# A fused attention and mixture-of-experts kernel: the waits of the first scores, the order of sends and loads on SyncE's queue, and where a normalised weight is made

## The chip, the cores and the metric

One core of one Trainium2 chip runs the whole program in one launch. The metric is the time of one execution on the device in microseconds (us); lower is better.

## The reference

`x` is 2 batches x 512 tokens x 128. Two layers follow each other, and each adds a mixture of experts to `x`. Cut to what matters:

```python
# layer 0, condition: causal attention, 16 heads of 8, over the words and one image key ahead of them
q, k_word, v_word = split(x @ c_attn_w + c_attn_b)
k = concat([cond @ uk_w.T + uk_b, k_word]); v = concat([cond @ uv_w.T + uv_b, v_word])
scores = q @ k.T / sqrt(8); scores = where(kj <= qi + 1, scores, -10000) + mask
a = softmax(scores) @ v @ c_proj_w + c_proj_b
# layer 0, experts: the two best of 8 by a @ expert_tokens.T, each a three-layer MLP with gelu, mean of both
x = x + experts0(a)
# layer 1, condition: a weight of its own for each batch, its rows normalised
w = scale * weight[:, :, :, 0] * cond[:, None, :]
w = w * rsqrt(sum(w * w, axis=2, keepdims=True) + 1e-8)          # 2 x 128 x 128
xc = einsum('boi,bil->bol', w, x)                                # first use of w
# layer 1, experts: top 2 of 8 with a capacity of 320 rows each, two-layer MLP, weighted by a softmax
x = x + experts1(xc)
```

## The kernel before

Engines run streams of their own and meet at semaphores. The stages are: a prologue, attention over 8 groups of 4 heads (batch 0 is groups 0 to 3, batch 1 groups 4 to 7), the experts of layer 0 in 23 blocks of 128 rows (`NB`; the first `LEAD` = 8 blocks are one for each expert), the condition of layer 1, and its 8 experts.

**Prologue.** TensorE (PE) transposes x and makes q and k of a batch as fp32 [128, 512] (`qkv_done`). VectorE (DVE) copies them out of PSUM with their bias (function `qkv(n)`; n = 0, 1 are q and k of batch 0, n = 2, 3 those of batch 1) and puts the image's key column into k (L1438 to L1442) ahead of `qkv(1)`. Each of the four is then cut into three bf16 parts: ScalarE (ACT) rounds the first part (L838), DVE takes the rest (`residue`, L1426), ACT rounds it (L840), DVE takes what is left (`last_part`, L1432). SyncE (SP) stores the parts to DRAM (`store_parts(b)`, L513, three stores for q and three for k), waits for them (`rows_stored`, L524), and loads them back in the layout of the scores: `load_rows(n)` has four loads for each group (L532, L533). GpSimd (POOL) writes constants, the mask (`place_mask`) and zeroes (`trim`). ACT fills constant rows of `qr` and `kr` (`fill_slots`).

Also in the prologue: the image's value is spread over `vimg_bd` (two DVE products L1452 and L1472 with `place`, PE matmuls L1017, DVE sums L1470 and L1479), the image's scores `simg` are made (PE L1027, DVE L1491), and so is the weight of layer 1 (`wc_sb`: DVE L1458 to L1463, ACT's square root L843, DVE L1482 to L1488, PE transposes L1033, DVE copy L1494).

**Attention.** One list, `schedule`, orders PE, ACT and DVE. For each group, the first half ("score") makes the scores with PE (L1052, and L1058 for the causal part), DVE takes the maxima over keys (L1568, L1574) and cuts them into parts (`maxima`), PE transposes these ("maxT", L1135), DVE copies them to `mrow` (L1585), and SP sends them into `qr` (`store_max`, L540). Two groups later the second half makes the scores again the other way round with the maximum in them (image scores L1071, which wait for `max_in`; others L1085, L1093), ACT takes the exponentials (L868, L874), and PE multiplies by v ("pv", L1106, L1110). The first two groups therefore have a first half alone. At fixed places of the list ACT and DVE also cut a tile of expert weights into two fp16 parts (`high_part` L848, `low_part` L1506); POOL loads these tiles into the four buffers of `w_ring` (L721).

Ahead of the whole list PE waits for everything in one place:

```python
            pe.wait_ge(v_ready, B)
            pe.wait_ge(simg_ready, 1)
            pe.wait_ge(wcT_ready, 1)
            pe.wait_ge(qkv_ready, 2 * B)
```

`score` itself waits for `qk_in[n]` (the four loads of its group) and for the mask. The reader of `wcT_sb` is the condition of layer 1, after all 23 blocks.

**Experts of layer 0.** In turn i PE makes the second layer of block i (L1227 or L1242), the first of block i + 2 (L1212) and the third of block i - 1 (L1263). DVE's turn i has `split_2(i)`, `result(i - 1)` (waits for an earlier result to be in DRAM), a copy of x, and `split_1(i + 2)` (L1699, L1701).

Of the kernel before, what the change touches and what calls it, by code (L numbers as in the profile page):

```python
# [5 lines left out]
ALU = mybir.AluOpType  # L6
# [8 lines left out]
P = 128  # L15
# [4 lines left out]
NG = H // G  # L20
# [93 lines left out]
def build(nc, x, cond, mask, attn_w, attn_b, proj_w, proj_b, uk_w, uk_b, uv_w, uv_b,  # L114
          et, W1, b1, W2, b2, W3, b3, l1w, gate_w, c_fc, fc_b, c_proj, pr_b, out):
    ctx = ExitStack()
    with ctx:
# [59 lines left out]
        wc_sb = sb("wc_sb", [P, B, P])  # L177
        wcT_sb = sb("wcT_sb", [P, B, P])
        iota_e = sb("iota_e", [P, R, E])
        base0 = sb("base0", [P, E])  # L180
# [37 lines left out]
        with ExitStack() as at:  # L218
# [11 lines left out]
            proj_sb = sb("proj_sb", [P, D], F32, at)  # L230
            nrm = sb("nrm", [P, B, 8], F32, at)
            turned = sb("turned", [P, P + HALF], BF16, at)
# [54 lines left out]
        def sems(names):  # L287
# [19 lines left out]
        masked = [sem(f"masked{b}") for b in range(B)]  # L307
        fill_ready, filled, trimmed, mask_stored, wqk_ready, own_ready = sems(
            "fill_ready filled trimmed mask_stored wqk_ready own_ready")

# [167 lines left out]
        def _(sp):  # L478
# [66 lines left out]
            rows_stored(0)  # L545
            load_rows(0)
            load_rows(1)
            store_parts(1)
            load_rows(2)
            load_rows(3)  # L550
            rows_stored(1)
            sp.wait_ge(trimmed, 2)
            for n in range(NG, groups):
                load_rows(n)
                store_max(n - NG)
            for n in range(groups - NG, groups):
                store_max(n)
# [58 lines left out]
        def _(pool):  # L616
# [94 lines left out]
            pool.wait_ge(mask_stored, 16)  # L711
            place_mask(0)
            pool.wait_ge(filled, 4)
            trim(1)
            place_mask(1)

            def load_weights(n):
# [6 lines left out]
            pool.wait_ge(qk_in[2], 64)  # L724
            for n in range(W_RING):
                load_weights(n)
# [81 lines left out]
        def _(act):  # L808
# [21 lines left out]
            fill_slots(qr, 1, 1)  # L830
            fill_slots(kr, 2, 1)

            for n in range(2 * B):
                b, i = divmod(n, 2)
                w = IMG + S if i else S
                src = k32[:, b, :] if i else q32[:, b, :]
                act.wait_ge(qkv_ready, n + 1)
                act.copy(part[:, n, 0, 0:w], src).then_inc(hi_ready, 1)  # L838
                act.wait_ge(mid_ready, n + 1)
                act.copy(part[:, n, 1, 0:w], res[:, i, 0:w]).then_inc(act_step, 1)  # L840

            act.wait_ge(var_ready, 1)
            act.activation(nrm[:, :, 2], nrm[:, :, 1], ACT.Sqrt).then_inc(sqrt_ready, 1)  # L843
# [136 lines left out]
        def _(pe):  # L980
# [3 lines left out]
            for b in range(B):  # L984
# [28 lines left out]
            pe.wait_ge(consts, 1)  # L1013
            for b in range(B):
                pe.wait_ge(vplace_ready, b + 1)
                for g in range(NG):
                    ins = mm(bank(3)[:, g * P:(g + 1) * P],  # L1017
                             hsel[:, g * G:(g + 1) * G, :].rearrange("p h c -> p (h c)"),
                             vplace[:, g * G:(g + 1) * G, :].rearrange("p h c -> p (h c)"),
                             start=True, stop=True)  # L1020
                ins.then_inc(vimg_done, 1)
            pe.wait_ge(kbd_ready, 1)
            for b in range(B):
                pe.wait_ge(qkv_ready, 2 * b + 1)
                for t in range(KC):
                    at_c = (b * KC + t) * H
                    ins = mm(bank(2)[:, at_c:at_c + H], q32[:, b, t * P:(t + 1) * P], kimg_bd[:, b, :],  # L1027
                             start=True, stop=True)
# [3 lines left out]
            for b in range(B):  # L1032
# [242 lines left out]
            for i in range(NB):  # L1275
                if i < LEAD:
                    second_fixed(i)
                else:
                    second_layer(i, of[i])
                if i + 2 < NB:  # L1280
                    if i + 2 == LEAD:
                        pe.wait_ge(tab_ready, 1)
                    if i + 2 >= LEAD:
                        of += table(mybir.EngineType.PE, 0, i + 2, 1)
                    first_layer(i + 2, of[i + 2])
                if i + 3 < NB:
# [103 lines left out]
        def _(dve):  # L1390
# [64 lines left out]
            qkv(3)  # L1455
            dve.wait_ge(cond_in, 48)
            for b in range(B):
                step(dve.scalar_tensor_tensor(out=wc_sb[:, b, :], in0=lw_sb, scalar=float(D) ** -0.5,  # L1458
                                              in1=cond_bc[:, b, :], op0=ALU.mult, op1=ALU.mult))
                step(dve.tensor_tensor_reduce(out=sq_sb, in0=wc_sb[:, b, :], in1=wc_sb[:, b, :], scale=1.0,  # L1460
                                              scalar=0.0, op0=ALU.mult, op1=ALU.add,
                                              accum_out=nrm[:, b, 0:1]))
            ts(nrm[:, :, 1], nrm[:, :, 0], 1e-8, None, ALU.add).then_inc(var_ready, 1)  # L1463
            for b in range(B):
# [3 lines left out]
                   ALU.add).then_inc(v_ready, 1)  # L1468
            dve.wait_ge(vimg_done, 1)
            tt(vimg_bd[:, 0], bank(3).rearrange("p (h c) -> p h c", c=32), onec, ALU.add  # L1470
               ).then_inc(vimg_ready, 1)
            ts(vplace, place, vimg[:, 1:2], None, ALU.mult).then_inc(vplace_ready, 1)  # L1472
            residue(2)

            last_part(2)
            residue(3)
            last_part(3)
            dve.wait_ge(vimg_done, 2)
            tt(vimg_bd[:, 1], bank(3).rearrange("p (h c) -> p h c", c=32), onec, ALU.add  # L1479
               ).then_inc(vimg_ready, 1)  # L1480
            dve.wait_ge(sqrt_ready, 1)
            step(dve.reciprocal(nrm[:, :, 3], nrm[:, :, 2]))  # L1482
            step(tt(nrm[:, :, 4], nrm[:, :, 3], nrm[:, :, 3], ALU.mult))
            step(tt(nrm[:, :, 5], nrm[:, :, 4], nrm[:, :, 1], ALU.mult))
            step(ts(nrm[:, :, 6], nrm[:, :, 5], -0.5, 1.5, ALU.mult, ALU.add))
            step(tt(nrm[:, :, 7], nrm[:, :, 6], nrm[:, :, 3], ALU.mult))
            for b in range(B):
                ins = ts(wc_sb[:, b, :], wc_sb[:, b, :], nrm[:, b, 7:8], None, ALU.mult)  # L1488
            ins.then_inc(wc_ready, 1)
            dve.wait_ge(simg_done, 1)  # L1490
            ts(simg[:, :, :, :].rearrange("p b t h -> p (b t h)"), bank(2)[:, 0:B * KC * H], -1.0, None, ALU.mult  # L1491
               ).then_inc(simg_ready, 1)
            dve.wait_ge(wcT_done, 1)
            copy(wcT_sb[:, :, :].rearrange("p b i -> p (b i)"), bank(3)[:, 0:B * P]).then_inc(wcT_ready, 1)  # L1494
            dve.wait_ge(simg_ready, 1)

            def low_part(n):
# [249 lines left out]
            for i in range(NB):  # L1747
# [227 lines left out]
```

## Time and profile before

| | |
|---|---|
| median of 3 runs | 371.51 us (367.05 to 371.9) |
| the profiled execution | 373.07 us |
| its span, first to last instruction | 371.3 us |
| mean granted clock of PE | 0.855 |
| busy: PE, DVE, ACT, POOL | 281.1, 263.1, 187.7, 134.9 us |

All durations below come from the one profiled execution; 1.77 us of it lie outside the span.

### The profile page before, as it was taken

What the parts mean: (1) busy time and instruction counts of PE and PEld (TensorE: products, weight loads), DVE (VectorE), ACT (ScalarE), POOL (GpSimd) and SP (SyncE); (2) the same over time, 40 slices, a digit from 0 to 9 for tenths busy, and PEclk for the clock granted to TensorE, in tenths of its full rate; (3) what the DMA queues carried; (4) which work ended last, traced back from release to release, by engine and by line L of the source; (5) the groups of instructions that cost most, each with busy time, mean ns of one, the idle gap of its engine ahead of it and who ended that gap; (6) DMA issues with size and microseconds to landing.
All of it is one profiled execution on the core that took longest, in us unless ns stands there. A gap on an engine that the chain in (4) does not pass through costs nothing.

```text
span 371.3 us, 8628 instructions
## 1 busy us (share of the span) xinstructions
PE 281.1 (76%) x3005; PEld 193.1 (52%) x3005; DVE 263.1 (71%) x689; ACT 187.7 (51%) x407; POOL 134.9 (36%) x191
## 2 busy tenths in 40 slices
PE   2947699888979976488999999999609193699700
PEld 2545354444435534488887666666409152488600
DVE  4687888778796786879876777777485785378403
ACT  7533068766777850466644444444563134357402
POOL 8820302112122148643543222222210476047760
PEclk9965569999999895599999999999855679599965
DMA  4169925643759523714882110100030011412114
GB/s 134 50 203 289 283 60 167 215 160 116 225 161 329 175 71 101 251 34 154 253 257 85 33 30 29 31 23 16 24 110 12 28 46 41 107 44 56 44 39 169
DMA packets 25563, 43.25 MB, mean 116 GB/s; under 512 B 4567, under 2 KB 16934, under 8 KB 25394
## 3 DMA queue, kind: packets, MB, share of 16 engines
q0 software_dynamic: 9072, 28.94, 24.1%
q1 hardware_dynamic: 16018, 13.43, 12.7%
q8 instruction: 26, 0.43, 0.5%
q10 hardware_dynamic: 432, 0.33, 0.4%
q14 instruction: 15, 0.12, 0.1%
HBM read 27.19 MB, written 15.40 MB: 115 GB/s over the span
## 4 chain that ended last, share of the span: by engine, by line
PE 44%; DVE 17%; POOL 11%; DMA 10%; issue 9%; ACT 7%; SPq 1%; ACTq 1%; POOLq 0%; DVEq 0%
PE pair L1242 9%; POOL y_rows L802 6%; POOL x_slots L746 4%; DMA y_rows<-y_sb,id_lead 4%; PE bank L1110 4%; PE bank L1263 3%; PE pair L1212 3%; DVE mA L1574 2%; PE bank L1085 2%; PE bank L1106 2%; PE pair L1052 2%; ACT p_ring L874 2%; PE bank L1252 2%; DMA back<-y_rows 2%; PE bank L1093 2%
## 5 line engine op out<-in xcount | busy, mean ns | idle before, releaser
L721 POOL DMA_DIRECT2D w_ring<-in_L_ffn_W_dram x24 | 18.0, 753 | 102.6 <-DVE w_sb L1506 86.9
L893 ACT ACTIVATE h<-pair,cols 128x128 f32<-128x128 f32 x108 | 30.8, 374 | 41.4 <-PE pair L1212 33.3
L874 ACT ACTIVATE p_ring<-bank 128x512 f32<-128x512 f32 x80 | 43.8, 599 | 15.4 <-PE bank L1093 15.0
L746 POOL DMA_INDIRECT x_slots<-sent,slot x32 | 35.6, 1112 | 31.6 <-DVE slot L1828 19.4
L786 POOL DMA_INDIRECT y_rows<-y_sb,id_now x19 | 20.5, 1077 | 58.1 <-DVE y_sb L1722 33.0
L1242 PE MATMUL pair<-w_sb,h 128*128 x180 | 41.3, 379 | 0.0
L1574 DVE TENSOR_REDUCE mA<-pair 128x2 f32<-128x768 f32 (+1 forms) x32 | 34.2, 1085 | 8.1 <-PE pair L1058 8.1
L1506 DVE SCALAR_TENSOR_TENSOR w_sb<-w_ring,w_sb 128x1024 f16<-128x1024 f32 x24 | 29.2, 1217 | 0.2 <-ACT w_sb L848 0.2
L893 ACT ACTIVATE h<-bank,cols 128x128 f32<-128x128 f32 x76 | 21.8, 368 | 14.1 <-PE bank L1227 6.8
L1242 PEld LDWEIGHTS pair<-w_sb,h 128*128 128x128 f16 x180 | 17.6, 98 | 17.9
L1052 PE MATMUL pair<-kr,qr 51*128 51x128 bf16 (+3 forms) x128 | 23.6, 348 | 4.1 <-DVE mA L1574 2.6
L1085 PE MATMUL bank<-qr,kr 54*128 54x512 bf16 (+3 forms) x128 | 23.9, 319 | 3.4 <-ACT p_ring L874 2.7
L848 ACT ACTIVATE w_sb<-w_ring 128x1024 f16<-128x1024 f32 x24 | 25.4, 1064 | 1.5 <-PE bank L1110 0.7
L1263 PE MATMUL bank<-w_sb,h 128*128 (+1 forms) x276 | 20.2, 223 | 3.1 <-DVE h L1711 3.0
L1110 PE MATMUL bank<-p_ring,v_sb 128*9 128x512 f32 (+3 forms) x256 | 21.7, 434 | 0.2 <-ACT p_ring L874 0.2
L1212 PE MATMUL pair<-xgT,w_sb 128*128 128x128 f16 x276 | 19.6, 220 | 2.6 <-issue 1.9
L1058 PE MATMUL pair<-causal_a,turned 64*128 64x128 bf16 x256 | 21.2, 246 | 0.0
L1368 PE MATMUL bank<-w_sb,hT 128*128 128x128 f16 (+1 forms) x288 | 19.0, 224 | 2.0 <-DVE hT L1879 2.0
L1212 PEld LDWEIGHTS pair<-xgT,w_sb 128*128 (+1 forms) x276 | 17.2, 99 | 6.3 <-issue 3.1
L1699 DVE TENSOR_SCALAR h<-h 128x512 f16<-128x512 f32 x23 | 10.2, 441 | 13.5 <-ACT h L893 13.5
L1368 PEld LDWEIGHTS bank<-w_sb,hT 128*128 128x128 f16 (+1 forms) x288 | 17.5, 104 | 3.9 <-DVE hT L1879 2.5
L1263 PEld LDWEIGHTS bank<-w_sb,h 128*128 128x128 f16 x276 | 17.0, 100 | 4.5 <-issue 4.3
(314 smaller groups left out, 648.2 us busy)
## 6 DMA issues: line engine op xcount, KB each, us to landing
w_ring<-in_L_ffn_W_dram POOLq DMA_DIRECT2D x24, 512.0 KB, 4.9
x_slots<-w_sb POOLq DMA_DIRECT2D x8, 516.0 KB, 5.1
fc_sb<-in_L_ffn_c_fc_dram POOLq DMA_DIRECT2D x4, 512.0 KB, 5.3
cp_sb<-in_L_ffn_c_proj_dram POOLq DMA_DIRECT2D x4, 512.0 KB, 6.4
back<-y_rows SPq DMA_DIRECT2D x8, 256.0 KB, 3.4
kr<-k_rows SPq DMA_DIRECT2D x16, 108.0 KB, 3.0
qr<-q_rows SPq DMA_DIRECT2D x16, 96.0 KB, 2.8
x_slots<-w_sb POOLq DMA_DIRECT2D x1, 1290.0 KB, 8.1
```

The lines of the kernel that those rows point to most:

```text
L746: pool.indirect_dma_start(dst, bass.IndirectOffsetOnAxis(ap=slots[:, k, b, r:r + 1], axis=0), row.bitcast(F16) if dst is x0_d else row, No ...
L874: act.activation(p_ring[:, w % P_RING, 0:width], bank(4 + v % 3)[:, 0:width], ACT.Exp).then_inc(exp_done, 1)
L893: ins = act.activation(to[:, c * P:(c + 1) * P], got[:, c * P:(c + 1) * P], ACT.Gelu, bias=cols[:, bass.ds(e * HC + (bias_row + c), 1)], s ...
L1052: mm(to[:, i, at:at + n_keys], qr[rows, n, pr, t * P:(t + 1) * P], kr[rows, n, pr, IMG:IMG + n_keys], start=True, stop=False, tile_positio ...
L1085: mm(bank(4 + (v + i) % 3)[:, at:at + S - kc * P], kr[rows, n, j // 2, IMG + kc * P:IMG + (kc + 1) * P], qr[rows, n, j // 2, kc * P:], sta ...
L1110: ins = mm(bank(7)[32 * j:32 * j + HD + 1, kc * P:], v_sb[:, b, kc, g * G + j, :], p_ring[:, p_index(n, k) % P_RING, at:at + S - kc * P], ...
L1212: ins = mm(bank(1 + s)[:, m * P:(m + 1) * P], w1_all[wq][:, bass.ds(e * HID + m * P, P)], xgT[:, s, xq, :], start=(n == 0), stop=(n == len ...
L1242: ins = mm(bank(3), h1[:, s, hq, k * P:(k + 1) * P], w2_all[wq][:, bass.ds(e * (HC * HID) + k * HID, HID)], start=(k == 0 and n == 0), sto ...
L1263: ins = mm(bank(5)[:, 0:D], h2[:, s, hq, k * P:(k + 1) * P], w3_sb[k][wq][:, bass.ds(e * P, P)], start=(k == 0 and n == 0), stop=(k == HC ...
L1368: ins = mm(bank(4 + e % 2)[0:k, t * P:t * P + D], hT[:, e % 2, hq, c, t * P:t * P + k], cp16[wq][:, e, c * D:(c + 1) * D], start=(c == 0 a ...
L1506: dve.scalar_tensor_tensor(out=lo, in0=w_ring[n % W_RING][:, :], scalar=W_UP, in1=hi, op0=ALU.mult, op1=ALU.subtract).then_inc(w_lo, 1)
L1574: dve.tensor_reduce(mA[:, b, t, at_head:at_head + 2], got[:, :, 0:n_keys], AX_X, ALU.max).then_inc(a_used, 1)
```

## The change

The scores no longer wait for `simg`, `vimg_bd` and `wcT_sb`; these waits stand ahead of the first image scores, or, for `wcT_ready`, behind the last block of layer 0's experts. PE's image matmuls go ahead of k's, and the image spread is split around `simg`. The second product with `place` and the making of `wc_sb` go to POOL, its squares to ACT; its normalisation and transposes go into turns 5 to 7 of layer 0's experts. ACT fills `kr` of batch 1 later. On SP's queue the maxima of group n are sent behind the loads of group n + 2, and POOL's first four weight tiles wait for later groups' rows. `nrm` moves out of the attention's buffers. Cut (two new semaphores and some renaming left out):

```diff
@@ SP
-            load_rows(0)
-            load_rows(1)
+            for n in range(3):
+                load_rows(n)
             store_parts(1)
-            load_rows(2)
+            store_max(0)
             load_rows(3)
+            store_max(1)
             rows_stored(1)
             sp.wait_ge(trimmed, 2)
             for n in range(NG, groups):
                 load_rows(n)
-                store_max(n - NG)
-            for n in range(groups - NG, groups):
+                store_max(n - 2)
+            for n in range(groups - 2, groups):
                 store_max(n)
@@ POOL
             place_mask(0)
+            pool.wait_ge(vimg_done, 1)
+            pool.wait_ge(trimmed, 1)
+            pool.tensor_scalar(vplace, place, vimg[:, 1:2], None, ALU.mult).then_inc(vplace_ready, 1)
             pool.wait_ge(filled, 4)
+            pool.wait_ge(vplace_ready, 2)
             trim(1)
             place_mask(1)
+            pool.wait_ge(cond_in, 48)
+            pool.wait_ge(trimmed, 2)
+            for b in range(B):
+                step(pool.tensor_tensor(wc_sb[:, b, :], lw_sb, cond_bc[:, b, :], ALU.mult))
+                pool.tensor_scalar(wc_sb[:, b, :], wc_sb[:, b, :], float(D) ** -0.5, None, ALU.mult
+                                   ).then_inc(wc_made, 1)
+            pool.wait_ge(squared, B)
+            pool.tensor_scalar(nrm[:, :, 1], nrm[:, :, 0], 1e-8, None, ALU.add).then_inc(var_ready, 1)
 ...
             pool.wait_ge(qk_in[2], 64)
-            for n in range(W_RING):
+            load_weights(0)
+            pool.wait_ge(qk_in[3], 64)
+            load_weights(1)
+            pool.wait_ge(qk_in[NG], 64)
+            for n in range(2, W_RING):
                 load_weights(n)
@@ ACT
             fill_slots(qr, 1, 1)
-            fill_slots(kr, 2, 1)
             for n in range(2 * B):
+                if n == 2:
+                    fill_slots(kr, 2, 1)
 ...
+            for b in range(B):
+                act.wait_ge(wc_made, b + 1)
+                act.activation(sq_sb, wc_sb[:, b, :], ACT.Square, accum_out=nrm[:, b, 0:1]).then_inc(squared, 1)
+                act.wait_ge(squared, b + 1)
             act.wait_ge(var_ready, 1)
@@ PE
             mm(bank(4), wqk[:, 0, :], xT[:, 0, :], start=True, stop=True).then_inc(qkv_done, 1)
-            mm(bank(5), wqk[:, 1, :], xT[:, 0, :], start=True, stop=True).then_inc(qkv_done, 1)
             pe.wait_ge(cols_ready, 1)
 ... (image matmuls, img_done)
+            mm(bank(5), wqk[:, 1, :], xT[:, 0, :], start=True, stop=True).then_inc(qkv_done, 1)
 ...
+            spread_vimg(0)          # L1017, now into bank 5
 ... (simg matmuls L1027, now into bank 4)
-            pe.wait_ge(wc_ready, 1)
-            pe.wait_ge(vimg_ready, B)
-            for b in range(B):
-                ins = tr(bank(3)[:, b * P:(b + 1) * P], wc_sb[:, b, :], ident[:, :])
-            ins.then_inc(wcT_done, 1)
+            spread_vimg(1)          # into bank 6
             pe.wait_ge(v_ready, B)
-            pe.wait_ge(simg_ready, 1)
-            pe.wait_ge(wcT_ready, 1)
-            pe.wait_ge(qkv_ready, 2 * B)
 ...
                 if kind == "s":
+                    if arg == [0, 0]:
+                        pe.wait_ge(simg_ready, 1)
+                        pe.wait_ge(vimg_ready, B)
+                        pe.wait_ge(qkv_ready, 2 * B)
 ...
                 if i >= LEAD:
                     transpose_z(i)
+                if i == LEAD - 2:
+                    pe.wait_ge(wc_ready, 1)
+                    for b in range(B):
+                        ins = tr(bank(6)[:, b * P:(b + 1) * P], wc_sb[:, b, :], ident[:, :])
+                    ins.then_inc(wcT_done, 1)
             third_layer(NB - 1, of[NB - 1])
+            pe.wait_ge(wcT_ready, 1)
@@ DVE, behind qkv(3)
-            (L1456 to L1463: wc_sb, its squares, + 1e-8)
+            dve.wait_ge(misc_in, 48)
             (L1466: v_sb, unchanged)
-            (L1470, L1472: vimg_bd of batch 0; vplace of batch 1)
+            spread_copy(0)          # L1470
             residue(2)
             last_part(2)
+            dve.wait_ge(simg_done, 1)
+            (L1491: simg, from bank 4)
             residue(3)
             last_part(3)
-            (L1479 vimg_bd of batch 1; L1481 to L1488 norm; L1491 simg; L1494 wcT_sb)
+            spread_copy(1)          # L1479
@@ DVE, experts of layer 0, behind split_1(i + 2)
+                if i == LEAD - 3:
+                    scale_wc()      # L1481 to L1488
+                if i == LEAD - 1:
+                    copy_wcT()      # L1494
```

## Rows read from the trace of the kernel before

**Rows 1.** Chain of waits, 15 to 33 us: start, duration, what ran
```profile
15.46 0.75 DVE k L1417
...
32.62 0.29 PE pair L1052 x2
```
**Rows 2.** Timeline of DVE, prologue to first maxima
```profile
14.22 1.21 DVE L1442 TENSOR_SCALAR k<-kimg,parity 128x2 f32<-128x2 f32 x2
...
19.83 0.75 DVE L1432 TENSOR_TENSOR part<-res,part 128x576 bf16<-128x576 f32 x1
...
31.98 0.42 DVE L1494 COPY wcT_sb<-pair 128x256 f32<-128x256 f32 x1 [0.58 <-PE pair L1033]
33.55 2.01 DVE L1568 TENSOR_REDUCE mA<-pair 128x4 f32<-128x512 f32 x2 [1.14 <-PE pair L1058]
```
**Rows 3.** Timeline of SP's queue: start, duration, line, transfer, count
```profile
18.59 2.38 SPq L513 DMA_DIRECT2D k_rows<-part  x3
24.16 0.34 SPq L532 DMA_DIRECT2D qr<-q_rows  x1
...
25.49 0.43 SPq L533 DMA_DIRECT2D kr<-k_rows  x1
...
43.72 1.67 SPq L540 DMA_DIRECT2D qr<-mrow  x2
...
52.69 1.46 SPq L540 DMA_DIRECT2D qr<-mrow  x2
```
**Rows 4.** Transfers issued at 20.5, then at 25.4: KB, us to landing
```profile
k_rows<-part SPq DMA_DIRECT2D x1, 432.0 KB, 3.5
...
kr<-k_rows SPq DMA_DIRECT2D x1, 108.0 KB, 2.8
```
**Rows 5.** Timeline of PE: image scores, first image scores, first scores of group 3
```profile
26.75 3.43 PE L1027 MATMUL pair<-kimg_bd,q 128*128 128x16 f32 x16
...
47.09 0.64 PE L1071 MATMUL bank<-qr,kr 128*64 128x512 bf16 x2
...
57.21 0.23 PE L1052 MATMUL pair<-kr,qr 51*128 51x128 bf16 x2
```
**Rows 6.** Timeline of POOL: two products of the mask's parts
```profile
12.24 1.15 POOL L687 TENSOR_TENSOR mres<-mask_sb,mpart 2x512 f32<-2x512 f32 x1
...
14.13 1.14 POOL L689 TENSOR_TENSOR mpart<-mres,mpart 2x512 bf16<-2x512 f32 x1
```
**Rows 7.** Timeline of ACT: the fill of batch 1's keys, the third tile's rounding
```profile
10.59 2.20 ACT L816 ACTIVATE kr<-fill 128x2304 f32<-128x2304 f32 x1
...
64.21 1.06 ACT L848 ACTIVATE w_sb<-w_ring 128x1024 f16<-128x1024 f32 x1
```
**Rows 8.** Weight tiles issued from 39.0 to 39.9: KB, median us to landing
```profile
w_ring<-in_L_ffn_W_dram POOLq DMA_DIRECT2D x2, 512.0 KB, 8.3
```
**Rows 9.** Timeline of DVE: the weight's normalisation in the prologue
```profile
29.72 0.17 DVE L1482 RECIPROCAL nrm<-nrm 128x2 f32<-128x2 f32 x1 [0.16 <-ACT nrm L843]
...
30.72 0.48 DVE L1488 TENSOR_SCALAR wc_sb<-wc_sb,nrm 128x128 f32<-128x128 f32 x2
```
**Rows 10.** Timeline of PE: the transposes of `wc_sb`
```profile
31.26 0.69 PE L1033 MATMUL pair<-ident,wc_sb 128*128 128x128 f32 x2 [1.08 <-DVE wc_sb L1488]
```
**Rows 11.** Timeline of DVE in layer 0's experts: the start of its turn 6
```profile
193.15 0.44 DVE L1709 TENSOR_SCALAR h<-h 128x512 f16<-128x512 f32 x1
```
**Rows 12.** Timeline of PE in layer 0's experts: the start of its turn 7
```profile
194.11 2.84 PE L1227 MATMUL bank<-h,w_sb 128*128 128x128 f16 x48
```
**Rows 13.** Stretches: PE, PEld, DVE, ACT, POOL busy, granted clock, DMA share, GB/s
```profile
200.00:250.00 50.00, 50.00 (x467) 33.95 (x466) 38.67 (x101) 25.15 (x88) 12.32 (x13) 1.00 0.11 32
```
**Rows 14.** The same view at PE's clock changes
```profile
22.00:24.00 2.00, 0.00 (x0) 0.00 (x0) 1.93 (x7) 0.00 (x0) 0.00 (x0) 0.50 0.57 200
...
50.00:52.00 2.00, 2.00 (x22) 1.33 (x18) 1.88 (x5) 1.46 (x3) 0.00 (x0) 0.50 0.04 8
52.00:54.00 2.00, 2.00 (x28) 1.10 (x26) 1.75 (x3) 2.00 (x4) 0.00 (x0) 0.96 0.00 0
```

More of the change, by code:

```diff
@@ L178, in build @@
         wcT_sb = sb("wcT_sb", [P, B, P])
+        nrm = sb("nrm", [P, B, 8])
         iota_e = sb("iota_e", [P, R, E])
@@ L230, in build @@
             proj_sb = sb("proj_sb", [P, D], F32, at)
-            nrm = sb("nrm", [P, B, 8], F32, at)
             turned = sb("turned", [P, P + HALF], BF16, at)
@@ L307, in build @@
         masked = [sem(f"masked{b}") for b in range(B)]
-        fill_ready, filled, trimmed, mask_stored, wqk_ready, own_ready = sems(
-            "fill_ready filled trimmed mask_stored wqk_ready own_ready")
+        fill_ready, filled, trimmed, mask_stored, wqk_ready, own_ready, wc_made, squared = sems(
+            "fill_ready filled trimmed mask_stored wqk_ready own_ready wc_made squared")
         a_done, a_used, m_parts, s_done, exp_done, pv_done, o_ready, cnt_ready, slot_ready, tab_ready = sems(
@@ L1013, in _, with spread_vimg @@
             pe.wait_ge(consts, 1)
-            for b in range(B):
+            def spread_vimg(b):
                 pe.wait_ge(vplace_ready, b + 1)
+                pe.wait_ge(qkv_ready, b + 2)
                 for g in range(NG):
-                    ins = mm(bank(3)[:, g * P:(g + 1) * P],
+                    ins = mm(bank(5 + b)[:, g * P:(g + 1) * P],
                              hsel[:, g * G:(g + 1) * G, :].rearrange("p h c -> p (h c)"),
@@ L1026, in _ @@
                     at_c = (b * KC + t) * H
-                    ins = mm(bank(2)[:, at_c:at_c + H], q32[:, b, t * P:(t + 1) * P], kimg_bd[:, b, :],
+                    ins = mm(bank(4)[:, at_c:at_c + H], q32[:, b, t * P:(t + 1) * P], kimg_bd[:, b, :],
                              start=True, stop=True)
             ins.then_inc(simg_done, 1)
-            pe.wait_ge(wc_ready, 1)
-            pe.wait_ge(vimg_ready, B)
-            for b in range(B):
-                ins = tr(bank(3)[:, b * P:(b + 1) * P], wc_sb[:, b, :], ident[:, :])
-            ins.then_inc(wcT_done, 1)
+            spread_vimg(1)
             pe.wait_ge(v_ready, B)
-            pe.wait_ge(simg_ready, 1)
-            pe.wait_ge(wcT_ready, 1)
-            pe.wait_ge(qkv_ready, 2 * B)
             def score(n, t, pair):
@@ L1455, in _ @@
             qkv(3)
[L1456 to L1463, printed above, removed]
+            dve.wait_ge(misc_in, 48)
             for b in range(B):
@@ L1468, in _, with spread_copy @@
                    ALU.add).then_inc(v_ready, 1)
[L1469 to L1472, printed above, removed]
+            def spread_copy(b):
+                dve.wait_ge(vimg_done, b + 1)
+                tt(vimg_bd[:, b], bank(5 + b).rearrange("p (h c) -> p h c", c=32), onec, ALU.add
+                   ).then_inc(vimg_ready, 1)
@@ L1473, in _ @@
+            spread_copy(0)
             residue(2)
             last_part(2)
+            dve.wait_ge(simg_done, 1)
+            ts(simg[:, :, :, :].rearrange("p b t h -> p (b t h)"), bank(4)[:, 0:B * KC * H], -1.0, None, ALU.mult
+               ).then_inc(simg_ready, 1)
             residue(3)
             last_part(3)
[L1478 to L1494, printed above, removed]
-            dve.wait_ge(simg_ready, 1)
+            spread_copy(1)
+            dve.wait_ge(simg_ready, 1)
+            def scale_wc():
+                dve.wait_ge(sqrt_ready, 1)
+                step(dve.reciprocal(nrm[:, :, 3], nrm[:, :, 2]))
+                step(tt(nrm[:, :, 4], nrm[:, :, 3], nrm[:, :, 3], ALU.mult))
+                step(tt(nrm[:, :, 5], nrm[:, :, 4], nrm[:, :, 1], ALU.mult))
+                step(ts(nrm[:, :, 6], nrm[:, :, 5], -0.5, 1.5, ALU.mult, ALU.add))
+                step(tt(nrm[:, :, 7], nrm[:, :, 6], nrm[:, :, 3], ALU.mult))
+                for b in range(B):
+                    ins = ts(wc_sb[:, b, :], wc_sb[:, b, :], nrm[:, b, 7:8], None, ALU.mult)
+                ins.then_inc(wc_ready, 1)
@@ L1497, in low_part, with copy_wcT @@
+            def copy_wcT():
+                dve.wait_ge(wcT_done, 1)
+                copy(wcT_sb[:, :, :].rearrange("p b i -> p (b i)"), bank(6)[:, 0:B * P]).then_inc(wcT_ready, 1)
             def low_part(n):
```

## The prediction

> **What bounds the kernel now.** I read the page for the stages, then the chain of waits from the start to the first scores [rows 1], and then the timeline of each engine and of SP's queue against it. The first score starts at 32.62 us. DVE's copy of the transposed weight, the last thing that PE waits for in its list of four, ends at 31.98 + 0.42 = 32.40 [rows 2]. That copy is for layer 1. What the score itself needs is the rows of group 0: SP issues the last of their four loads at 25.49 [rows 3], and such a load lands 2.8 us after its issue [rows 4], at 28.3. So PE stands 32.6 - 28.3 = 4.3 us for results that the first scores don't read. From the first scores on PE, DVE and ACT follow one list, and POOL's tiles and SP's sends hang on that list, so a start that comes earlier moves all of attention with it; nothing in it has a time of its own. The rows themselves hang on a second chain: the last store of batch 0's k parts is issued when `last_part(1)` is done, 19.83 + 0.75 = 20.58 [rows 2], takes 3.5 us [rows 4], and the loads begin at 24.16 [rows 3].
>
> **Part 1: the waits leave (gain 4.3 us).** With the loads where they are now, the first score starts at 28.3 and not 32.6. What is late next is PE itself and DVE. PE has now the second spread (4 matmuls) and the 16 matmuls of `simg`, 3.43 us at half clock [rows 5], ahead of the scores; in the new order they begin as soon as `vplace` is there, about 17.7, and `qkv(2)`, about 18.3, are ready, and end at about 22. The second spread waits for POOL's product, at about 19 + 1.2 = 20.2, and ends by 24.2 even at half clock. DVE must be free when the first maxima are due, 33.55 - 32.62 = 0.9 us behind the first score [rows 1, 2].
>
> **Part 2: the rows come earlier (gain 1.7 us).** The image's matmuls go ahead of k's, which frees the DVE chain that builds k. Today `qkv(1)` starts at 15.46 [rows 1], behind the two tiny products L1442, which take 1.21 us from 14.22 [rows 2]. These ran while POOL's L689 ran, 14.13 to 15.27 [rows 6]; the first of the two ended as it ended. In the new order the image's result comes at 11.3 + 0.65 = 11.95; DVE takes it when `qkv(0)` is done at 12.17, and the two products fall at about 12.6, beside L687, 12.24 to 13.39 [rows 6]. They end at about 13.7. PE's k matmul ends at 11.95 + 1.7 = 13.65, so both are ready together and `qkv(1)` starts at about 13.8: 1.68 us earlier. The five DVE steps from there to `last_part(1)` stay in their order, and ACT, whose fill of 2.20 us [rows 7] now stands behind batch 0's parts, is not late for any of them. The last store goes at 20.58 - 1.68 = 18.9, has landed at 22.45, and the last load of group 0, which follows the first by 25.49 - 24.16 = 1.33 us [rows 3], lands at 22.5 + 1.33 + 2.8 = 26.6. The first score starts at about 26.7, which is 5.9 us before 32.62. Bounds of this part: 0, if the two products wait for L689 again, and 2.0, if they needn't wait at all and only PE's matmul sets the time.
>
> The trace shows one thing that speaks against moving work to POOL: a DVE product of two columns took over 1 us for as long as a POOL product ran [rows 2, 6]. The Trainium skill (SBUF — State Buffer, the engine side of its two sides) calls the port pair that DVE and GpSimd share an exclusive lock, held for a whole instruction, and counts products by a scalar and sums of two SBUF inputs on DVE among those that contend. The trace agrees in that pair of rows. By that rule POOL's five new products would stop DVE's b = 1 steps now and then.
>
> What I make of it goes by the rows: POOL's new product of 512 columns is nearest to L687 and L689, 1.15 us each, and the four of 128 columns to a quarter to a third of that, 0.3 to 0.4; together 2.5 us from 19 to 24 us, in which DVE works on batch 1. If each microsecond of them stopped DVE, it would be free at 26.3 + 2.5 = 28.8 in place of 26.3 (I add the DVE steps up from 13.8: four of `qkv(0..1)`'s batch to 18.9, `qkv(3)`, v and the spread to 21.4, then `residue(2)` to `spread_copy(1)` with two waits of 0.65 for ACT to 26.3). It is wanted at 26.7 + 0.9 = 27.6. So between 0 and 1.2 us of this could show, and I take 0, as many of DVE's steps there read PSUM, or wait for ACT anyway. ACT fills 2.20 us between the batches (17.9 to 20.1) and is still ahead of `residue(2)` at 21.4.
>
> **Part 3: SP's and POOL's queues (0 us, at most 2.2).** Every DMA that moves: SP issues three groups' loads (12 of 0.47, to 28.1), six stores (to 31.5), then stands at `store_max(0)` until `mrow` is copied. Today that is sent at 43.72 [rows 3], so at 37.8 then. No send is gained by the new order as such: today's loads were all issued by 38.2, ahead of the copy. Behind it now lie the loads of group 3, 39.5 to 41.3, landing by 44.2; group 3's first score, 57.21 today [rows 5], is due at 51.3. Group 4's loads go behind `store_max(1)` (52.69 today [rows 3], 46.8 then), land at about 52.3, and are due at 61.5. POOL's weight tiles 2 and 3 wait for these. Tile 2 is issued at about 52.3; at the longest landing seen, 8.3 us [rows 8], it is there at 60.6, and ACT wants it at 64.21 - 5.9 = 58.3 [rows 7]. The 8.3 us are from a moment with four tiles and rows in flight together, and two tiles fly here, so I take nearer 5 us, and 0; the bound is 2.2 us. Tile 1, issued at 44.2, has until 53.2.
>
> **Part 4: the weight of layer 1 among the experts (cost 1.0 us).** The squares on ACT and POOL's product lie in ACT's idle time between 25 and 41 us. The normalisation is 1.5 us of DVE, 29.72 to 31.20 [rows 9]. It lands in DVE's turn 5 behind `split_1(7)`, so it starts when turn 6 starts today, 193.15 [rows 11], and ends at 194.7. PE, at the end of its turn 6, today goes straight on at 194.11 [rows 12]; now it waits there until 194.75, and the two transposes, 0.69 us at half clock [rows 10], take about 0.35. PE starts turn 7 at 195.1: 1.0 us late. From here on PE has no idle time at all, 50.00 of 50 us [rows 13], so the microsecond is not recovered. Bounds: 0.35 (the transposes alone, if DVE is early) and 1.6. The copy to `wcT_sb` (0.42) has DVE's idle time, 38.67 of 50 us busy [rows 13], as its cover.
>
> **The sum.** -4.3 - 1.6 (parts 1 and 2, with 0.1 us from the landing to the matmul) + 0 + 1.0 = -4.9 us. Against the profiled execution that is 373.07 - 4.9 = 368.2; it lies 1.56 above the median, to which the same gain is applied: 371.51 - 4.9 = **366.6 us**, 1.3% less.
>
> **Rivals.**
> A. PE's clock gives more. It was at half (1.2 of 2.4 GHz) from before 22 us, when PE had no work [rows 14], and came back at 52.1, when PE had been without a pause since 47.1. Where it stays up longer or comes back sooner, the 5 us from 47.1 to 52.1, all PE, halve (2.5), and some 1.5 us of DVE's waits for PE in the two groups ahead go: 362.6. For it: the prologue's matmuls now lie closer together, up to about 22, and pauses get shorter. Against: PE still stands from about 24 to 26.7.
> B. The rows don't come earlier: L1442 is caught by POOL's product again, or the stores queue. Then only 4.3 - 1.0 is gained: 368.2.
> C. Something late eats a part: weight tile 2 (2.2 us) or DVE not free (1.2): 367.8 to 370.
> D. Slower. PE's clock stays at half when the second half of the scores begins. The place is the stretch behind 46 us. Today's 52.1 to 62 would hold some 9 us of PE work at full clock, which at half take 9 more: 366.6 + 9 = 375.6. It decides if the exponentials or the weight tiles let PE pause in those first 6 us, in which it has no pause today [rows 14]. One more such stretch makes it over 2%, 384.
> E. The change doesn't do what it says: the rows, with DMA crowded, land at 32 anyway. Nothing in the trace is in their way at 22 us, 366.6 + 5.9 = 372.5.
>
> **How the numbers follow.** The forecast (gain between 3.5 and 7) has 0.52, A 0.20, B 0.10, C 0.11, D 0.05, E 0.02. The likeliest case gives 366.6. The range reaches from A, 362.2, to C and the worst of the bounds, 370: outside are D, E and the far end of A, some 0.15. Two per cent, 7.4 us, is about what a measurement of this kernel can tell from no change; the three runs before alone lie 1.3% apart. Over 2% faster means under 364.1: A and a little of the forecast, 0.24. Over 2% slower, above 378.9, is the far end of D alone: 0.03. The rest, 0.73, is within.
>
> **What the new profile would show.** Right: the first L1052 at 26 to 27.5 us; L1442 short or ending by 13.8; the first load on SP's queue near 22.5; the image scores L1071 near 41.2; no idle time of ACT before L848 at its third tile; a PE pause of about 0.6 us before the L1033 transposes at about 189 us, with the span behind it as before. Wrong: a first score at 28 or later (B), PE or L1568 waiting in the first group for DVE (part 2), a granted clock of 1.00 well ahead of 46 us (A) or still 0.50 past 50 (D), ACT idle on `w_ring` (C), or a pause above 1.6 us at the transposes (part 4).

## The result, and the profile after

| | before | changed |
|---|---|---|
| median of 20 runs each | 371.12 us | 367.42 us |
| lowest to highest | 367.05 to 372.95 | 363.74 to 369.42 |
| the profiled execution's span | 371.3 us | 366.8 us |
| PE's mean granted clock in it | 0.855 | 0.858 |

The ratio is 0.9906, 95% interval 0.988 to 0.9932: the change saves 0.7 to 1.2%, 2.5 to 4.5 us. The forecast was 366.6 us, 1.3% less, added up from a gain of 4.9 us.

The chain of waits of the changed kernel around the first scores (start, duration, what ran; L1071 is what L1052 was):

```profile
21.81 1.89 PE bank L1042 x8
23.70 4.20 issue
27.90 0.29 PE pair L1071 x2
```

The first score starts at 27.90 in place of 32.62 [rows 1], 4.72 us earlier. PE is idle 4.20 us ahead of it and waits for rows, as SP's queue shows; the second row is the last of group 0's four loads, the others are the first load and the first two sends of maxima:

```profile
22.79 0.34 SPq L532 DMA_DIRECT2D qr<-q_rows  x1
...
24.13 0.43 SPq L533 DMA_DIRECT2D kr<-k_rows  x1
...
39.00 1.66 SPq L540 DMA_DIRECT2D qr<-mrow  x2
...
47.97 1.47 SPq L540 DMA_DIRECT2D qr<-mrow  x2
```

The transfers view, for those issued at 19.6 (the last store) and at 24.13, gives the microseconds to landing:

```profile
k_rows<-part SPq DMA_DIRECT2D x1, 432.0 KB, 3.1
...
kr<-k_rows SPq DMA_DIRECT2D x1, 108.0 KB, 3.7
```

24.13 + 3.7 is 27.8: the load that took 2.8 us [rows 4] now takes 3.7. DVE's timeline (idle before an instruction and its releaser in brackets) shows where the chain ahead of the loads comes from:

```profile
12.59 0.98 DVE L1471 TENSOR_SCALAR k<-kimg,parity 128x2 f32<-128x2 f32 x2
13.90 0.75 DVE L1446 TENSOR_SCALAR k<-bank,cols 128x512 f32<-128x512 f32 x1 [0.34 <-PE bank L1025]
14.57 1.28 DVE L1455 TENSOR_TENSOR res<-q,part 128x512 f32<-128x512 f32 x1
...
18.88 0.75 DVE L1461 TENSOR_TENSOR part<-res,part 128x576 bf16<-128x576 f32 x1
...
26.44 0.68 DVE L1494 TENSOR_TENSOR vimg_bd<-bank,early 128x512 f32<-128x512 f32 x1
28.83 2.01 DVE L1596 TENSOR_REDUCE mA<-pair 128x4 f32<-128x512 f32 x2 [1.72 <-PE pair L1077]
```

`qkv(1)` starts at 13.90, 1.56 us earlier than before [rows 1], but `last_part(1)` at 18.88, only 0.95 earlier than its 19.83 [rows 2]. POOL explains it:

```profile
14.16 1.15 POOL L690 TENSOR_TENSOR mpart<-mres,mpart 2x512 bf16<-2x512 f32 x1
...
19.64 1.58 POOL L716 TENSOR_SCALAR early<-early,vimg 128x512 f32<-128x512 f32 x1 [0.59 <-PE bank L1042]
...
22.39 1.19 POOL L697 DMA_DIRECT2D kr<-mask_parts  x2
...
24.46 0.91 POOL L725 TENSOR_SCALAR wc_sb<-wc_sb 128x128 f32<-128x128 f32 x1
```

The second sum of the mask, L690, runs from 14.16 to 15.31, and DVE's residue beside it lasts 1.28 us, where 0.68 is its time alone. The third row is batch 1's mask, sent just ahead of the loads.

The rest of attention keeps most of the lead. PE's timeline for the image scores of groups 0 and 1 and, in the experts, the end of turn 6 with the transposes that were moved there:

```profile
42.37 0.64 PE L1090 MATMUL bank<-qr,kr 128*64 128x512 bf16 x2
...
53.08 0.41 PE L1090 MATMUL bank<-qr,kr 128*64 128x512 bf16 x2
...
187.83 0.27 PE L1216 MATMUL pair<-identh,xg 128*128 128x128 f16 x2
...
189.21 0.44 PE L1320 MATMUL bank<-ident,wc_sb 128*128 128x128 f32 x2 [0.42 <-DVE wc_sb L1517]
189.48 2.84 PE L1250 MATMUL bank<-h,w_sb 128*128 128x128 f16 x48
...
202.14 0.61 PE L1275 MATMUL bank<-ident,z 128*128 128x128 f32 x4
```

42.37 against 47.09 [rows 5] is the same 4.72 us. From the first row of turn 6's end shown here to the second block's transposes is 202.14 - 187.83 = 14.31 us; before, the same two (L1193 and L1252) are 206.77 - 193.29 = 13.48 apart. The moved weight costs 0.83 us. The rows before:

```profile
193.29 0.27 PE L1193 MATMUL pair<-identh,xg 128*128 128x128 f16 x2
...
206.77 0.61 PE L1252 MATMUL bank<-ident,z 128*128 128x128 f32 x4
```

4.72 - 0.83 = 3.9 us, within the interval of the timed runs. The profiled spans differ by 4.5; the rest is in the experts, where DVE's wait for a result to be in DRAM (L1722, now L1750) was 1.42 us and is 0.32.

Everything that the change touches lies ahead of the first matmul of layer 1's condition, so its start gathers all gains and losses. Before, and in the changed kernel:

```profile
278.54 2.08 PE L1307 MATMUL pair<-wcT_sb,x_sb 128*128 128x128 f32 x8 [9.09 <-DVE x_sb L1789]
...
273.94 2.05 PE L1336 MATMUL pair<-wcT_sb,x_sb 128*128 128x128 f32 x8 [9.15 <-DVE x_sb L1821]
```

It is 4.60 us earlier. The experiments below give this place too, as "layer 1".

### The profile page after: what moved, and what is told of

Same layout as the page of the kernel before. It is cut to its first block, busy times and chain, and to the rows that moved or that the text cites. A ratio compares the mean times of both kernels' runs of the same rounds, so it can differ in the third digit from the quotient of the medians.

```text
span 366.8 us, 8637 instructions
## 1 busy us (share of the span) xinstructions
PE 279.3 (76%) x3005; PEld 191.7 (52%) x3005; DVE 261.1 (71%) x681; ACT 188.1 (51%) x411; POOL 140.3 (38%) x197
## 4 chain that ended last, share of the span: by engine, by line
PE 46%; DVE 14%; POOL 11%; DMA 10%; issue 10%; ACT 6%; SPq 1%; ACTq 1%; POOLq 0%; DVEq 0%
PE pair L1265 10%; POOL y_rows L819 6%; POOL x_slots L763 4%; DMA y_rows<-y_sb,id_lead 4%; PE bank L1129 4%; PE bank L1286 3%; PE pair L1235 3%; DVE mA L1602 3%; PE bank L1104 2%; PE pair L1071 2%; PE bank L1125 2%; DMA back<-y_rows 2%; ACT p_ring L896 2%; PE bank L1275 2%; PE bank L1112 2%
## 5 line engine op out<-in xcount | busy, mean ns | idle before, releaser
L915 ACT ACTIVATE h<-pair,cols 128x128 f32<-128x128 f32 x108 | 30.7, 375 | 40.6 <-PE pair L1235 32.8
L1071 PE MATMUL pair<-kr,qr 51*128 51x128 bf16 (+3 forms) x128 | 23.7, 350 | 7.7 <-issue 4.2
L870 ACT ACTIVATE w_sb<-w_ring 128x1024 f16<-128x1024 f32 x24 | 25.4, 1064 | 1.7 <-DMA w_ring<-in_L_ffn_W_dram 1.0
L1596 DVE TENSOR_REDUCE mA<-pair 128x4 f32<-128x512 f32 (+1 forms) x16 | 15.3, 956 | 6.3 <-PE pair L1077 6.2
```

Of the source, the lines that this page charges most:

```text
L915: ins = act.activation(to[:, c * P:(c + 1) * P], got[:, c * P:(c + 1) * P], ACT.Gelu, bias=cols[:, bass.ds(e * HC + (bias_row + c), 1)], s ...
L1071: mm(to[:, i, at:at + n_keys], qr[rows, n, pr, t * P:(t + 1) * P], kr[rows, n, pr, IMG:IMG + n_keys], start=True, stop=False, tile_positio ...
```

## The experiments

The ratio of each is to the kernel before. The runs of one kernel spread by some 4 to 6 us, so where an effect is under 2 us the time doesn't tell it, and the place of an event in the one profiled execution has to. The changed kernel was run again as a base:

> The changed kernel itself, the base for the others of this set. The gain is said to lie at the first score (27.9 against 32.6 us) less what the weight of layer 1 costs among the experts (0.85 us): about 367 us and a first score at 27.9 again. The rival that PE's clock makes the difference expects the first score's place to vary little while the time moves by more than 2 us against the kernel before.

It took 367.57 us, ratio 0.9919 (0.9879 to 0.996), first score 28.01. Its span was 364.6, 2.2 us under that of the first profile, with the first score 0.1 us later and layer 1 at 274.70, 0.76 us later. So what made this execution short lies behind that place, in code that no experiment edits. One stretch there, first profile, then this one (PE, PEld, DVE, ACT, POOL busy, granted clock, DMA share, GB/s):

```profile
274.00:284.00 10.00, 9.91 (x49) 9.82 (x49) 4.70 (x30) 3.90 (x8) 0.00 (x0) 0.54 0.01 2
...
274.00:284.00 10.00, 7.04 (x49) 6.97 (x49) 7.16 (x44) 4.32 (x8) 0.00 (x0) 0.81 0.05 19
```

The same 49 matmuls took 9.91 us at a mean granted clock of 0.54 and 7.04 us at 0.81. From layer 1 to the end of the span it is 92.9 us in the first profile, 89.9 in this one, and 88.4 to 93.3 over all profiles here. That is most of the spread of single executions. Ahead of layer 1 the two profiles of one kernel lie 0.76 us apart, which is the measure for the small effects below.

**The weight's wait put back.**

```diff
@@ PE, ahead of the first scores (and gone from turns 6 and 7)
+            pe.wait_ge(wc_ready, 1)
+            for b in range(B):
+                ins = tr(bank(3)[:, b * P:(b + 1) * P], wc_sb[:, b, :], ident[:, :])
+            ins.then_inc(wcT_done, 1)
             pe.wait_ge(v_ready, B)
+            pe.wait_ge(wcT_ready, 1)
@@ DVE, behind spread_copy(1)
+            scale_wc()
+            copy_wcT()
```

> Everything of the change stays, but the weight's normalisation, its transposes and its copy stand ahead of the first scores again (DVE behind the second image spread, PE transposes into bank 3, PE waits for the copy). If this wait was what held the scores: ACT's square root ends at 29.3, normalisation 1.5, transposes 0.7, copy 0.4, so the first score at about 32.2, 4.3 us later than in the changed kernel, and the 0.85 us pause among the experts is gone: +3.5 us, near 371, as the kernel before. If the earlier rows or the new queue order made the gain, the time stays near 367.5.

370.53 us, ratio 0.9988 (0.9957 to 1.0019), no different from the kernel before. PE's timeline:

```profile
32.17 0.29 PE L1076 MATMUL pair<-kr,qr 51*128 51x128 bf16 x2 [0.56 <-issue]
...
46.64 0.64 PE L1095 MATMUL bank<-qr,kr 128*64 128x512 bf16 x2
```

The first score is back at 32.17, as expected, with everything else of the change in place, and layer 1 starts at 278.79. The wait for layer 1's weight is what held the scores: 4.3 us. The 0.45 us that are left against the kernel before are not the rows' (group 0's last load lands at 27.6 here, and PE is idle for 8.50 us ahead of the transposes): DVE's normalisation ends 0.33 us earlier, and `simg` no longer stands between it and the copy.

**The image's matmuls behind k's again.**

```diff
             mm(bank(4), ...).then_inc(qkv_done, 1)
+            mm(bank(5), wqk[:, 1, :], xT[:, 0, :], start=True, stop=True).then_inc(qkv_done, 1)
             pe.wait_ge(cols_ready, 1)
 ...
-            mm(bank(5), wqk[:, 1, :], xT[:, 0, :], start=True, stop=True).then_inc(qkv_done, 1)
```

> The changed kernel with PE's k matmul of batch 0 ahead of the image's matmuls again. By the account of the two traces the DVE chain starts 1.0 to 1.6 us later again: the last store of batch 0's k parts near 20.6 and not 19.6, first score near 29, time +1.0 us. If the chain isn't what sets the rows (DMA throughput instead), the first score stays at 27.9.

First score 28.70, 0.7 to 0.8 us later than in the two profiles of the changed kernel; 368.53 us, ratio 0.9892 (0.9853 to 0.993), which can't tell it from the changed kernel. The order of PE's matmuls is worth 0.75 us of start in these profiles, under half of the 1.7 that the prediction gave it. At layer 1 nothing of it is seen: 274.05, between the two profiles of the changed kernel.

**The old order of the queues.**

```diff
@@ SP
-            for n in range(3):
-                load_rows(n)
+            load_rows(0)
+            load_rows(1)
             store_parts(1)
-            store_max(0)
+            load_rows(2)
             load_rows(3)
-            store_max(1)
 ...  (store_max(n - NG) in the loop)
@@ POOL
-            load_weights(0)
-            pool.wait_ge(qk_in[3], 64)
-            load_weights(1)
-            pool.wait_ge(qk_in[NG], 64)
-            for n in range(2, W_RING):
+            for n in range(W_RING):
                 load_weights(n)
```

> The changed kernel with the order of SP's loads and sends as before (two groups, stores, two groups, the rest; maxima of group n behind the loads of group n + 4) and all four weight tiles ahead once group 2's rows are in. The prediction gave the new order nothing: the same first score and the same time within 0.5 us. The rival that sending maxima ahead of loads is worth something expects the first image scores (L1090) and the time 1 us or more later; the rival that holding back rows and tiles cost something expects it 0.5 to 1 us earlier.

371.94 us, ratio 1.0028 (0.9996 to 1.006), layer 1 at 279.48: the whole gain is gone. The first two rows are of PE's timeline, the others of the chain of waits:

```profile
27.87 0.29 PE L1066 MATMUL pair<-kr,qr 51*128 51x128 bf16 x2 [5.49 <-issue]
...
46.90 0.64 PE L1085 MATMUL bank<-qr,kr 128*64 128x512 bf16 x2 [4.49 <-DMA qr<-mrow]
...
38.97 0.91 SPq L540
39.92 6.84 DMA qr<-mrow
```

The first score starts at 27.87, as early as ever, and PE then stands 4.49 us ahead of the first image scores: two transfers of 6 KB, sent at 38.97, are in only at 46.76, the last 6.84 us after its issue. POOL and the stretches tell what they stand among:

```profile
36.86 3.00 POOL L733 DMA_DIRECT2D w_ring<-in_L_ffn_W_dram  x4 [9.20 <-DMA kr<-k_rows]
...
36.00:40.00 4.00, 2.48 (x24) 1.13 (x18) 3.31 (x7) 0.00 (x0) 3.00 (x4) 0.50 1.00 249
40.00:44.00 4.00, 1.67 (x20) 0.83 (x18) 3.42 (x6) 0.00 (x0) 0.00 (x0) 0.50 0.87 287
```

Four tiles (2 MB) and the rows of groups 3 and 4 were issued just ahead, and the DMA share is 1.00 and 0.87; from 38.9 to 46.8 us POOL's queue still moves 1.99 MB. In the changed kernel the share is 0.23 and 0.39:

```profile
36.00:40.00 4.00, 2.48 (x24) 1.14 (x20) 3.29 (x7) 0.00 (x0) 0.00 (x0) 0.50 0.23 84
40.00:44.00 4.00, 3.27 (x36) 1.70 (x36) 3.45 (x6) 0.81 (x2) 0.00 (x0) 0.50 0.39 110
```

This refuted what the prediction said of the queues. The next two runs took the halves apart.

**Tiles early, and sends late, each alone.**

```diff
@@ tiles early: POOL's four tiles together, SP's order stays new
@@ sends late: SP's order as before, POOL's waits stay new
```

> The changed kernel with POOL's four weight tiles issued together once group 2's rows are in (near 33 us); SP's order stays new. In the kernel with both queues old the first maxima took 6.84 us to land and the first image scores stood 4.5 us for them. If the weight tiles alone held them up, the maxima, sent at 39, land some 5 us later and the image scores start 1 to 4 us after 42.4. If the rows of groups 3 and 4 did, the image scores start at 42.4 as in the changed kernel, and the time is its own.

> The other half: SP's order as before (rows of groups 3 and 4 ahead of the first maxima), POOL's tiles wait for the rows of groups 2, 3 and 4 as in the changed kernel. Those rows are now early, so the tiles follow within 3 us of each other from 37 us on. If tiles in flight delay the maxima, this kernel stands for them too, 2 to 4.5 us at the first image scores, and is 2 to 4 us slower than the changed one; if only the order on SP's queue mattered it would also be slow; if neither, 42.4 and no loss. Together with the run before it this tells whether both halves of the new order are needed.

Their first image scores (tiles early, then sends late):

```profile
42.73 0.64 PE L1086 MATMUL bank<-qr,kr 128*64 128x512 bf16 x2 [0.49 <-DMA qr<-mrow]
...
43.84 0.64 PE L1089 MATMUL bank<-qr,kr 128*64 128x512 bf16 x2 [1.41 <-DMA qr<-mrow]
```

They took 367.22 us (0.9917, 0.9887 to 0.9947) and 368.03 us (0.9941, 0.9908 to 0.9974). PE's pause is 0.5 us with tiles early, 1.4 with the sends late, and 4.5 with both: neither half alone makes the loss. The tiles by themselves, issued from 32.8, are about half in by 38.9 (0.97 MB of POOL's queue are still moved after it), and the last of the two sends takes 2.85 us. With the rows of groups 3 and 4 ahead of them nearly all of the 2 MB is still to come when the maxima are sent. The second kernel is no clean half, as its tiles follow the rows from 37.35 on; its send takes 3.76 us. By layer 1 it has lost more than its pause: 276.26 against 273.94, while tiles early is at 273.50.

**The new order alone in the kernel before.**

> The kernel before with nothing but the new order of SP's loads and sends and POOL's waits for its tiles. In the kernel before the maxima of group 0 are sent at 43.7 us, when the rows and tiles issued from 31 to 40 are almost in, and the first image scores stand for nothing; so the order alone gives 0 (first score 32.6, image scores 47.1, ratio 1.00), and its 4 us in the changed kernel come only together with the earlier start. The rival, that the order is worth some us in any case, expects a ratio of 0.99 or less.

371.42 us, ratio 1.0011 (0.9972 to 1.0051), first score 32.61, first image scores 47.06, as expected, and layer 1 at 278.16. So the order is worth nothing that shows while the scores start at 32.6, and 4 us once they start at 27.9.

**Two losses in the rows' chain, and one among the experts.** First, batch 1's mask rows go behind the first weight tile:

```diff
             trim(1)
-            place_mask(1)
 ...
             load_weights(0)
+            place_mask(1)
```

> The changed kernel with batch 1's mask rows (two small DMAs by POOL at 22.4 and 23.0 us) placed behind the first weight tile, at about 33. In the changed kernel the last load of group 0 landed 3.7 us after its issue and not 2.8 as before. If the mask's DMAs beside the loads are the cause, it lands in about 2.9 and the first score starts at 27.1, 0.8 earlier; if group 1's and 2's loads behind it or the last stores are, the first score stays at 27.9.

First score 27.07. Group 0's last load, issued at 24.04 (transfers view):

```profile
kr<-k_rows SPq DMA_DIRECT2D x1, 108.0 KB, 2.9
```

That is the expected 2.9 in place of 3.7: two small transfers of another queue cost the load 0.8 us. With the mask beside it the same load took 3.8 us in the second profile of the changed kernel and 3.5 with the weight put back, so the size is 0.6 to 0.9. 367.14 us, ratio 0.9896 (0.9837 to 0.9955), layer 1 at 273.40. Second, POOL makes the mask's parts ahead of its last constants (L658 to L661 in that kernel, and a wait for `consts` in front of the zeroing):

> The changed kernel with POOL's four steps on the mask (two casts, two sums) ahead of its last constants, at about 8 to 11.7 us. In the changed kernel DVE's first residue took 1.28 us in place of 0.68 while POOL's second sum ran (14.16 to 15.31), and the two tiny products 0.98 us. If POOL's sums held DVE up, the residue takes 0.68 again, the two products 0.3 to 0.4, the last store of batch 0's k parts goes 0.6 us earlier, and the first score starts at about 27.3. If DVE's slow steps have another cause, they stay as they are.

```profile
12.59 0.47 DVE L1471 TENSOR_SCALAR k<-kimg,parity 128x2 f32<-128x2 f32 x2
13.43 0.75 DVE L1446 TENSOR_SCALAR k<-bank,cols 128x512 f32<-128x512 f32 x1 [0.37 <-PE bank L1025]
14.10 0.68 DVE L1455 TENSOR_TENSOR res<-q,part 128x512 f32<-128x512 f32 x1
```

The residue takes 0.68 again and the tiny products 0.47. First score 27.23; 367.6 us, ratio 0.9931 (0.9894 to 0.9969). Not all of the earlier start is the sum's: PE's matmul for k took 1.54 us here and 2.02 in the changed kernel, and `qkv(1)` started 0.47 us earlier by that. Layer 1 starts at 274.55, no earlier. In both kernels the third group's image scores stood for their maxima, 0.76 and 0.57 us (0.34 in the second profile of the changed kernel, not at all in the first). Third, the transposes one turn later:

```diff
-                if i == LEAD - 2:
+                if i == LEAD - 1:
                     pe.wait_ge(wc_ready, 1)
 ...
-                if i == LEAD - 1:
+                if i == LEAD:
                     copy_wcT()
```

> The changed kernel with PE's transposes of the layer 1 weight, and DVE's copy of them, one turn of the experts' loop later (turns 7 and 8 in place of 6 and 7). In the changed kernel PE stood 0.42 us for the normalised weight and the two transposes took 0.44. If that pause is a loss of its own, it is gone and the time is 0.4 us less; if PE only waits for DVE elsewhere in its place, nothing changes. 0.4 us is below what the timed runs tell; the trace's idle time before the transposes and the start of PE's next second layer decide.

The idle time of 0.42 us ahead of the transposes is gone, and DVE's copy now delays PE later by some of it: from turn 6's end to the second block's transposes it takes 202.20 - 188.25 = 13.95 us, against 14.31 and, before, 13.48. So 0.36 of the 0.83 us come back on this stretch, which neither the timed runs (367.66 us, 0.9928, 0.9898 to 0.9957) nor the start of layer 1 (273.89) resolve.

**Together.** The three in one kernel, and that kernel with the tiles in pairs:

> The changed kernel with the mask's sums first, batch 1's mask rows behind the first weight tile, and the transposes one turn later. If the three losses are separate (0.6 to 0.7, 0.8 and 0.4 us), the first score starts at about 26.4 and the time is 1.5 to 2 us below the changed kernel's. The rival is that a later wait takes it back: the third group's image scores stood 0.6 to 0.8 us for their maxima in the two kernels that started earlier.

> As e10, and the weight tiles two at a time: 0 and 1 once group 2's rows are in (about 32), 2 and 3 once group 3's are (about 44), none in the burst of three at 53. If that burst is what holds up the third group's maxima, the 0.6 to 0.8 us stand before the third image scores goes and the time is that much below e10; the first image scores, with 1 MB in flight until about 38, may wait up to 0.5 us.

The first has the lowest median here, of 6 runs: 365.52 us, ratio 0.9859 (0.982 to 0.9899), first score 26.25, 1.65 us ahead of the changed kernel's, image scores at 40.72. The third group's image scores stood 0.21 us for their maxima:

```profile
61.60 0.41 PE L1090 MATMUL bank<-qr,kr 128*64 128x512 bf16 x2 [0.21 <-DMA qr<-mrow]
```

Its interval overlaps that of the changed kernel, and its trace keeps little of the lead:

```profile
273.60 2.05 PE L1336 MATMUL pair<-wcT_sb,x_sb 128*128 128x128 f32 x8 [9.38 <-DVE x_sb L1821]
```

That is 0.34 us ahead of the first profile of the changed kernel and 1.10 ahead of the second, from a start 1.65 and 1.76 ahead. So the three steps make the rows earlier; that they make the program faster is not shown. Tiles in pairs took the wait of 0.21 us away: 366.81 us, 0.9871 (0.9816 to 0.9926), layer 1 at 272.63, and a first score at 26.75, 0.5 later. These 0.97 us at layer 1 are little more than the 0.76 by which two executions of one kernel differ.

## Why the prediction was right, and where it wasn't

**The main step, the wait (part 1), was right.** It gave 4.3 us to the wait for layer 1's weight; putting that wait back moved the first score from 27.9 to 32.17, 4.3 us, and the time to that of the kernel before. The range held: 367.42 us against 366.6. The likeliest case did not quite: it was a gain of 4.9 us, and 3.7 lie between the two medians, with 4.5 at the upper end of the interval. The kernel before had a median of 371.12 in the 20 runs and not the 371.51 of the three that the forecast starts from, which by luck brought the time 0.4 us nearer.

**Part 2 was mis-sized: 1.7 us forecast, 0.45 us had** (the rows land at 27.8 where 28.3 was before). Three parts of it can be told. (a) `qkv(1)` started at 13.90, near the 13.8 forecast. (b) The residue behind it was stopped by POOL's second sum: 0.6 us, as shown by moving the sum. The prediction named the lock between DVE and POOL for the tiny products of a scalar and looked for it in POOL's new work; it had L689 at 14.13 to 15.27 in its rows, its own `qkv(1)` at 13.8 puts the residue at about 14.5, and it didn't lay the one on the other. By the Trainium skill (SBUF — State Buffer, Who interferes with whom) a DVE sum with two SBUF inputs also stands for a POOL op that reads SBUF. The prediction had quoted that rule, and the trace agrees with it: 1.28 against 0.68 us. (c) The last load took 3.7 us and not 2.8, as batch 1's mask, which the change moved from 20.25 to 22.39, then lay beside the loads: 0.8 us. The store ahead of the loads gave 0.4 back (3.1 and not 3.5). The step that failed is the assumption that a transfer keeps its latency when POOL's DMAs are moved past it; the prediction followed SP's queue for this and not POOL's. The forecast of the first score was 26.7; the two kernels with both losses mended start at 26.25 and 26.75.

**Part 3 was wrong as a statement and right in the sum.** It said that no send is gained by the new order. In the kernel before that is so (ratio 1.0011). With the scores starting early it isn't: in the old order the first maxima meet 2 MB of tiles and two groups' rows, and the whole gain is lost (ratio 1.0028). The prediction had the reason in a row of its own, tiles that take 8.3 us to land with four in flight [rows 8], and applied it to the tiles but not to the 12 KB that the whole schedule waits for. Had the queues been left as they were, the same reasoning would have forecast -4.9 us, and that kernel's ratio to the one before is 1.0028. That the change had the new order in it is what saved the forecast. What it said of the rest held: group 3's and group 4's rows came in time, and the first image scores kept the full lead.

**Part 4 was right within 0.2 us:** 1.0 forecast, 0.83 measured, with a pause of 0.42 where about 0.6 was forecast.

**POOL's new products** were underestimated (1.58 us for 512 columns, 0.46 to 0.91 for 128, against 1.15 and 0.3 to 0.4) and cost nothing: DVE was free at 27.12 and wanted at 28.8.

**The rivals.** None took place as a whole. A, more clock at the first exponentials, is not seen: in the second profile PE's mean granted clock from 44 to 48 us was 0.79 and not 0.53, and the third group's image scores started at 63.48 and not 63.45; what the clock does give lies behind layer 1. B is the nearest. Its price, 368.2, is as far from the measured 367.42 as the forecast is, and its gain of 3.3 us is closer to the measured 3.7 than 4.9 is. The first score, 27.90 and 28.01, lies outside the 26 to 27.5 named for the forecast and on the edge of the 28 named for B. Its cause for the larger half, a DVE step held by a product of POOL, took place one step further on, in the residue and not in L1442, which ended at 13.57. C and D didn't happen: no image scores or tiles of the changed kernel's first two groups stand for a transfer.

## What to carry to other kernels

A stage's start is held by whatever stands in one joint list of waits; check for each whether its consumer is the next stage at all. When a start moves earlier, ask what the small messages of the new schedule will now meet on the DMA engines: what was sent into quiet before may be sent into the bulk loads then. Lay every instruction of the other engine over each step that you move, not only the new ones.

## What the hardware showed that was not expected

- Two transfers of 6 KB took up to 6.84 us to land at a DMA share of 0.81 to 1.00, on another queue than the 2 MB of tiles; in the changed kernel, with a share of 0.23 to 0.39, nobody waited for them.
- Two mask transfers of 24 KB issued by POOL from 22.39 to 23.58 us, ahead of a row load at 24.13, added 0.8 us to its landing (3.7 against 2.9).
- A product by a scalar on POOL took 0.52 to 0.92 us for 128 columns and 1.58 for 512 on 128 partitions, with DVE busy beside it; the same 512 columns took 0.48 us on DVE.
- The same 49 matmuls from 274 to 284 us took PE 9.91 us in one execution of the changed kernel and 7.04 in another, at a mean granted clock of 0.54 and 0.81.
